# Flamingo block, eight cores: a bias taken in as a 97th row of the context product, gates loaded with the head input, epsilon written by VectorE, first softmax's inputs in another order

## The chip, the cores and the metric

The kernel runs on all 8 NeuronCores of one Trainium2 chip. Each core takes one of the 8 batch elements (128 tokens of width 128) through the whole block; the cores exchange nothing. The metric is device time in microseconds of the slowest core. The kernel before takes 44.88 us, the median of 3 runs (44.86 to 44.92).

## The reference

Per batch element, with x 128x128 and a context c of 77x128:

```python
x = x + tanh(g_xattn[0]) * L0_xattn(c, c, layernorm(x), mask, W_merge, b_merge)
x = x + tanh(g_ffn[0])   * L0_ffn(layernorm(x), ...)
x = x + tanh(g_xattn[1]) * L1_xattn(layernorm(x), c, ...)
x = x + tanh(g_ffn[1])   * L1_ffn(layernorm(x), ...)
# L0_xattn: scores = q k^T / sqrt(128); masked; att = softmax(scores); atted = (att v)^T
#           return einsum('bdl,ol->bdo', atted, W_merge) + b_merge
```

The L0 feed-forward is a causal convolution of three taps, a pointwise product with silu, a router that takes 2 of 8 experts, an RMS norm and a small gelu network. The L1 feed-forward routes each token to 8 of 64 experts and adds a shared one. The change touches the first line, with its gate, its softmax and its bias, and some orders in the second.

## The kernel before

Five engines run five lists of instructions written by hand; every dependence between them is a semaphore (`signal` and `wait` by name in `once`), and each engine works through its list in order. Nothing is looped over tiles in the first two thirds: each stage is a few whole 128x128 operations, fp32, and each fp32 product is two passes on TensorE. The last third loops over nine groups of experts (`raise_group`, `lower`).

Loads are issued by SyncE in the order head (x, its transpose, the context's transpose), gated (gates and the bias b_merge, repeated on 128 partitions), conv, expert bias, and the large ones; ScalarE issues the mask and xattn0 (W_merge transposed and the context rows).

The first stage is the softmax over 77 context rows. TensorE makes the key sums (`ksum_ps`) and the scores from raw x; VectorE corrects both for the mean (`offset`, L462; `masked`, L464), takes the maximum, scales by the reciprocal deviation that GpSimd raised (`power`, L309), ScalarE exponentiates (L376), VectorE normalises (`att_n`, L476). The merge weights are scaled by the gate on ScalarE (L373) and centred on VectorE. TensorE then makes G = att_n^T x gated_merge (77 x 130; column 128 carries an epsilon, column 129 a mean), VectorE copies it (L483), and x1 is made in PSUM as `xb` + context^T G, once upright (`x1_ps`) and once turned (`x1T_ps`). `xb` is centred x plus the gated, centred bias: ScalarE centres x (L370) and scales the bias (L374), GpSimd takes the means (L332, L334), VectorE adds (L480).

Behind that: ScalarE squares x1 (L381), GpSimd makes the reciprocal norm (L309), TensorE spreads it over a bank (L655, the rstd row), VectorE makes u (L490), TensorE the convolution (L664). Before the convolution stand four one-row products that put the expert bias into the banks (L659 to L661). `logits0_ps` and `hp_ps` share a bank; column 128 of `hp_ps` gets the epsilon of the RMS norm from a product of 1x1 (L629) ahead of the key sums.

`keep_warm(bank, n)` (L620) issues n bf16 products of constant ones, 256 columns, whose result is not read. There are 10 before the epsilon product, 3 behind it, 12 behind the scores, 4 behind the router bias, 2 before the product of the keys with the query weights (L697), and more later.

Of the kernel before, what the change touches and what calls it, by code (L numbers as in the profile page):

```python
# [9 lines left out]
ALU = mybir.AluOpType  # L10
# [3 lines left out]
P = 128  # L14
# [28 lines left out]


def flamingo_core(nc, gated_in, head_in, mask, xattn0_in, conv_in, expert_T, expert_b, ffn0_in, ff_up, xattn1_in, up_w, down_w, out):
# [16 lines left out]
    WARM_UP = 13  # L62
# [19 lines left out]
    with ExitStack() as ctx:  # L82
        def sb(name, shape, dt=F32):
            return ctx.enter_context(nc.sbuf_tensor(name, shape, dt))


        gated = sb("gated", [P, gated_in.shape[1]])
# [12 lines left out]
        def part(tile, pack, name):  # L100
            return tile[:, PACKED[pack][0][name]]

        gates, b_merge = (part(gated, "gated", n) for n in ("gates", "b_merge"))
        x_in, x_T, ctx_T = (part(head, "head", n) for n in ("x", "x_T", "ctx_T"))
        merge_T = part(xattn0, "xattn0", "merge_T")
        ctx_in = xattn0[0:LK, PACKED["xattn0"][0]["ctx"]]
# [8 lines left out]
        rms_eps_root = sb("rms_eps_root", [1, 1])  # L115
# [8 lines left out]
        merge_b = sb("merge_b", [P, D])  # L124
        merge_b_sum = sb("merge_b_sum", [P, 1])
        merge_b_mean = sb("merge_b_mean", [P, 1])
# [23 lines left out]
        G = sb("G", [LK, DX])  # L150
        xc = sb("xc", [P, D])
        xb = sb("xb", [P, DX])
# [77 lines left out]
        def sem(name):  # L230
            return ctx.enter_context(nc.semaphore(name))


        gated_loaded, head_loaded, mask_loaded, xattn0_loaded = sem("gated_loaded"), sem("head_loaded"), sem("mask_loaded"), sem("xattn0_loaded")
# [13 lines left out]
            "merge_b_mean_ready neg_mean_ready x_centred xb_ready xb_mean_ready pwk_ready ffd_ready g_norm_ready ffu_mean g_ffu_ready "  # L248
# [28 lines left out]
        @block.sync  # L277
        def _(sp):

            sp.dma_start(head[:], head_in).then_inc(head_loaded, 16)  # L280
            sp.dma_start(gated[:], gated_in).then_inc(gated_loaded, 16)
            sp.dma_start(conv[:], conv_in).then_inc(conv_loaded, 16)
            sp.dma_start(eb[0:P:P // CHUNKS, :], expert_b).then_inc(eb_loaded, 16)
            sp.dma_start(ffn0[:], ffn0_in).then_inc(ffn0_loaded, 16)
            sp.dma_start(ffu[:], ff_up).then_inc(ffu_loaded, 16)
            sp.dma_start(expT[:], expert_T).then_inc(exp_loaded, 16)
            sp.dma_start(xattn1[:], xattn1_in).then_inc(xattn1_loaded, 16)
            for cols, loaded in zip(UP_PARTS, up_loaded):
                sp.dma_start(up_sb[:, cols], up_w[:, cols]).then_inc(loaded, 16)
            sp.dma_start(down_sb[:], down_w).then_inc(down_loaded, 16)  # L290
            wait(sp, "out_ready")
            sp.dma_start(out, x_out[:]).then_inc(stored, 16)
            sp.wait_ge(stored, 16)

        @block.gpsimd
        def _(pool):
# [20 lines left out]
            g.memset(rms_eps_root[:], float(RMS_EPS * D) ** 0.5).then_inc(once["consts_ready"], 1)  # L317
# [3 lines left out]
            g.memset(xb[:, EPS_AT:MEAN_AT], float(LN_EPS * D) ** 0.5).then_inc(once["eps_ready"], 1)  # L321
# [33 lines left out]
        def _(act):  # L355
# [77 lines left out]
        def _(dve):  # L433
# [17 lines left out]
            signal(v.memset(gl_T[HID:, :], 1.0), "gl_ones_ready")  # L451

# [30 lines left out]
            signal(v.tensor_copy(G[:], G_ps), "G_copied")  # L483
# [21 lines left out]
            dve.wait_ge(once["consts_ready"], 5)  # L505
# [100 lines left out]
        def _(pe):  # L606
# [27 lines left out]
            keep_warm(5, 12)  # L634
# [6 lines left out]
            wait(pe, "xb_ready")  # L641
            wait(pe, "xb_mean_ready")
# [7 lines left out]
            product(bias_ps, pw_T, dwb, "bias_ready")  # L650
            product(logits0_ps, ones_pp[0:1, :], r0b[0:1, :], stop=False)
# [45 lines left out]
            keep_warm(2, 2)  # L697
# [133 lines left out]
```

## Time and profile before

| | |
|---|---|
| median of 3 runs | 44.88 us (44.86 to 44.92) |
| the profiled execution | 44.91 us |
| its span on the slowest core (7) | 43.1 us |
| spans of the eight cores | 42.0 to 43.1 us |
| TensorE busy, of the span | 39.2 us (91%) |
| VectorE, ScalarE, GpSimd busy | 23.0, 23.6, 10.1 us |
| the product of constant ones (L623) | 43 times, 8.6 us |

The span reaches from the first to the last instruction of a core; 1.8 us lie around it. Busy TensorE is not TensorE at its peak: a fifth of its busy time is products that nobody reads. Only the order of time, engine beside engine, tells what waits for what. All times in it are microseconds from the span's start of the core.

### The profile page before, as it was taken

The page shows a single profiled execution, that of the slowest core. Times are in us where ns is not written, and L with a number is a line of the kernel's source. Part 1 is how long each engine was busy: PE and PEld are TensorE (multiplying, and loading weights), DVE is VectorE, ACT ScalarE, POOL GpSimd, SP SyncE. Part 2 cuts the span into 40 slices and gives each one's busy share as a digit, 9 for nine tenths or more (in the row PEclk, how much of TensorE's full clock was granted, in tenths as well). Part 3 has the DMA queues.
Part 4 walks back from the last instruction along what each step waited for, and adds up shares of the span by engine and source line. Part 5 has one row for each costly group of instructions (what it writes and reads, how often), then busy time and mean ns, then how long its engine had stood idle before and what let it go on. Part 6 is the DMA issues. An engine that isn't in the chain of part 4 may idle for free.

```text
span 43.1 us, 842 instructions; the slowest of 8 cores (42.0 to 43.1 us)
## 1 busy us (share of the span) xinstructions
PE 39.2 (91%) x282; PEld 34.1 (79%) x282; DVE 23.0 (53%) x87; ACT 23.6 (55%) x59; POOL 10.1 (23%) x35
## 2 busy tenths in 40 slices
PE   2999999999999999999997899999999999999700
PEld 2758867999598858978566699979999999999500
DVE  2105486202637795365286249988999997000110
ACT  0490949427330999514999749699659791000000
POOL 3605530008700000130500074809180000000000
PEclk9999999999999999999999999999999999999999
DMA  0288798999999999999974100000000000000001
GB/s 0 41 251 110 111 204 250 288 265 299 261 276 313 342 338 332 332 339 370 291 323 201 65 0 8 0 0 0 15 0 0 0 0 0 0 0 0 0 8 53
DMA packets 1928, 6.13 MB, mean 142 GB/s; under 512 B 351, under 2 KB 1156, under 8 KB 1796
## 3 DMA queue, kind: packets, MB, share of 16 engines
q1 hardware_dynamic: 1636, 5.94, 47.3%
q10 hardware_dynamic: 288, 0.14, 1.1%
q8 instruction: 2, 0.03, 0.3%
q14 instruction: 2, 0.02, 0.1%
HBM read 6.02 MB, written 0.07 MB: 141 GB/s over the span
## 4 chain that ended last, share of the span: by engine, by line
PE 75%; DVE 9%; ACT 7%; issue 2%; POOL 1%; DVEq 0%
PE bank L610 31%; PE bank L748 17%; PE bank L623 15%; PE bank L741 8%; PE bank L680 3%; ACT L362 3%; DVE allowed L575 2%; ACT squares L381 2%; DVE gbest L570 2%; POOL rstd L309 1%; PE bank L616 1%; DVE x2c_total L556 1%; ACT att L416 1%; DVE x_out L603 1%; ACT sg L422 1%
## 5 line engine op out<-in xcount | busy, mean ns | idle before, releaser
L623 PE MATMUL bank<-const-bfloat16-1.0 128*128 128x256 bf16 x43 | 8.6, 357 | 0.8 <-PEq L823 0.8
L741 PE MATMUL bank<-x3c_T,up_sb 128*128 128x128 f32 x68 | 8.3, 276 | 0.0
L741 PEld LDWEIGHTS bank<-x3c_T,up_sb 128*128 128x128 f32 x68 | 7.9, 192 | 0.0
L748 PE MATMUL bank<-down_sb,hid 128*128 128x128 f32 x64 | 7.5, 275 | 0.0
L362 ACT ACT_TABLE_LOAD x5 | 6.4, 1283 | 1.7 <-PEq L823 1.6
L748 PEld LDWEIGHTS bank<-down_sb,hid 128*128 128x128 f32 x64 | 7.3, 192 | 0.0
L623 PEld LDWEIGHTS bank<-const-bfloat16-1.0 128*128 128x128 bf16 x43 | 5.1, 127 | 2.2 <-issue 0.7
L309 POOL TENSOR_TENSOR rstd<-ssq,neg_half 128x1 f32<-128x1 f32 x4 | 2.2, 560 | 15.7 <-ACT squares L381 15.7
L427 ACT ACTIVATE relu<-bank 128x512 f32<-128x512 f32 (+1 forms) x9 | 5.1, 568 | 1.5 <-PE bank L741 1.3
L595 DVE TENSOR_TENSOR hid<-sq,c_T 128x512 f32<-128x512 f32 x8 | 5.7, 759 | 0.2
L352 POOL TENSOR_TENSOR sq<-relu 128x512 f32<-128x512 f32 x3 | 3.1, 1040 | 2.6 <-ACT relu L427 2.6
L430 ACT ACTIVATE sq<-relu 128x512 f32<-128x512 f32 (+1 forms) x6 | 3.6, 596 | 0.2
L603 DVE SCALAR_TENSOR_TENSOR x_out<-bank,esum,x3s 128x128 f32<-128x128 f32 x1 | 0.4, 351 | 4.3 <-PE bank L748 4.3
L381 ACT ACTIVATE squares<-bank 128x129 f32<-128x129 f32 x4 | 1.1, 278 | 2.4 <-PE bank L610 2.4
L610 PE MATMUL bank<-expT,y_T 128*128 128x256 f32 x8 | 2.0, 388 | 0.0
L519 DVE TENSOR_TENSOR es_w<-es,rw 128x256 f32<-128x256 f32 x4 | 1.6, 426 | 0.1
L610 PEld LDWEIGHTS bank<-expT,y_T 128*128 128x128 f32 x8 | 1.4, 189 | 0.2
L397 ACT ACTIVATE es<-bank 128x256 f32<-128x256 f32 x4 | 1.5, 378 | 0.1
L680 PE MATMUL bank<-ident,es_w 128*128 128x128 f32 x8 | 1.5, 294 | 0.0
L454 DVE BATCH_NORM_STATS2 bn<-head 128x6 f32<-128x128 f32 x1 | 0.3, 294 | 2.1 <-DMA head<-head_in 2.1
L680 PEld LDWEIGHTS bank<-ident,es_w 128*128 128x128 f32 x8 | 0.8, 141 | 0.7 <-DVE es_w L519 0.5
L392 ACT ACTIVATE s_T<-bank,conv_bias 128x128 f32<-128x128 f32 x1 | 0.4, 367 | 1.4 <-PE bank L610 1.4
(191 smaller groups left out, 62.7 us busy)
## 6 DMA issues: line engine op xcount, KB each, us to landing
down_sb<-down_w SPq DMA_DIRECT2D x1, 2176.0 KB, 18.8
up_sb<-up_w SPq DMA_DIRECT2D x2, 768.0 KB, 12.0
up_sb<-up_w SPq DMA_DIRECT2D x1, 640.0 KB, 8.8
expT<-expert_T SPq DMA_DIRECT2D x1, 512.0 KB, 5.8
xattn<-xattn_in SPq DMA_DIRECT2D x1, 321.0 KB, 6.8
ffn<-ffn_in SPq DMA_DIRECT2D x1, 225.0 KB, 4.9
head<-head_in SPq DMA_DIRECT2D x1, 166.5 KB, 2.6
xattn<-xattn_in ACTq DMA_DIRECT2D x1, 128.0 KB, 3.4
```

Source lines behind the costliest of these rows:

```text
L309: signal(g.tensor_tensor(rstd[:, n:n + 1], var, neg_half[:], ALU.pow), rstd_name)
L352: g.tensor_tensor(sq[:, cols], relu[:, cols], relu[:, cols], ALU.mult).then_inc(squared_pool, 1)
L362: a.activation(unused[:, n:n + 1], neg_half[:], function)
L381: signal(a.activation(squares[:, n, :], src, ACT.Square, scale=scale, accum_out=ssq[:, n:n + 1]), name)
L427: a.activation(relu[:, cols], z_bank[n % Z_BANKS][:, 0:cols.stop - cols.start], ACT.Relu).then_inc(relu_done, 1)
L430: a.activation(sq[:, cols], relu[:, cols], ACT.Square).then_inc(squared_act, 1)
L595: v.tensor_tensor(hid[:, (n - 1) * GW:n * GW].rearrange("p (j t) -> p j t", t=P), sq[:, group_slice(n)].rearrange("p (j t) -> p j t", t=P) ...
L610: last = mm(dst, a_, b_, start=start, stop=stop)
L623: mm(bank[spare][:, 0:2 * P], bf16_ones[:, 0:P], bf16_ones, start=True, stop=True)
L680: last = mm(comb_ps, es_w[:, e, :], ident[:], start=e == 0, stop=e == E0 - 1, is_transpose=True)
L741: last = mm(dst, up_sb[:, at:at + P], x3c_T[:], start=True, stop=True)
L748: last = mm(routed_ps, hid[:, at:at + P], down_sb[:, SH + at:SH + at + P], start=n == 1 and j == 0, stop=n == GROUPS and j == JB - 1)
```

## The change

Four edits, which hang together.

1. The gates travel as four more columns of the head input; the DMA `gated` is gone. The bias b_merge becomes row 96 of the context rows in xattn0. ScalarE scales that one row by the gate behind the exponential, VectorE centres it into row 96 of G and writes 1.0 over the bias in the context rows, so that the product context^T G, now over 97 rows, adds it. Rows 77 to 95 of G are cleared at the start. `xb` is gone; the products take centred x (`xc`) directly.
2. The epsilon of the RMS norm is written into PSUM by a VectorE memset; the 1x1 product is gone, and the 10 + 3 warm-ups ahead of the key sums become 12 in a row. Behind the scores there are 8 for 12.
3. The negated mean is made by ScalarE. GpSimd's reciprocal deviation stands right behind the mask.
4. Two of the four expert-bias products move behind the convolution and the first router product. The two x2 products that stood there move ahead of the product of the keys with the query weights, in place of two warm-ups.

```diff
     return {
-        "gated": columns(gates=4, b_merge=D),
-        "head": columns(x=D, x_T=D, ctx_T=LK),
+        "head": columns(x=D, x_T=D, ctx_T=LK, gates=4),
...
-    WARM_UP = 13
+    WARM_UP = 12
+    BIAS_ROW = 96
...
-        ctx_in = xattn0[0:LK, PACKED["xattn0"][0]["ctx"]]
+        ctx_in = xattn0[0:BIAS_ROW + 1, PACKED["xattn0"][0]["ctx"]]
+        b_merge = xattn0[BIAS_ROW:BIAS_ROW + 1, PACKED["xattn0"][0]["ctx"]]
...
             sp.dma_start(head[:], head_in).then_inc(head_loaded, 16)
-            sp.dma_start(gated[:], gated_in).then_inc(gated_loaded, 16)
...
-            g.memset(rms_eps_root[:], float(RMS_EPS * D) ** 0.5).then_inc(once["consts_ready"], 1)
...
-            wait(pool, "ln0_mean")
-            signal(g.tensor_scalar(neg_mean[:], mv[:, 0:1], -1.0, None, ALU.mult), "neg_mean_ready")
             wait(pool, "first_const")
             power(0, var_eps[:], "ln0_var", "ln0_rstd")
-            wait(pool, "merge_b_ready")
-            signal(g.tensor_scalar(merge_b_mean[:], merge_b_sum[:], 1.0 / D, None, ALU.mult), "merge_b_mean_ready")
-            wait(pool, "merge_b_mean_ready")
-            signal(g.tensor_tensor(xb[:, MEAN_AT:], merge_b_mean[:], mv[:, 0:1], ALU.add), "xb_mean_ready")
+            wait(pool, "ln0_mean")
+            signal(g.tensor_scalar(xc[:, MEAN_AT:], mv[:, 0:1], 1.0, None, ALU.mult), "xc_mean_ready")
...
-            act.wait_ge(gated_loaded, 16)
+            act.wait_ge(head_loaded, 16)
             signal(a.activation(tg[:], gates, ACT.Tanh), "gates_ready")
-            act.wait_ge(head_loaded, 16)
+            wait(act, "ln0_mean")
+            signal(a.activation(neg_mean[:], mv[:, 0:1], ACT.Copy, scale=-1.0), "neg_mean_ready")
             wait(act, "neg_mean_ready")
-            signal(a.activation(xc[:], x_in, ACT.Identity, bias=neg_mean[:]), "x_centred")
+            signal(a.activation(xc[:, 0:D], x_in, ACT.Identity, bias=neg_mean[:]), "x_centred")
...
-            signal(a.activation(merge_b[:], b_merge, ACT.Copy, scale=tg[:, 0:1], accum_out=merge_b_sum[:]), "merge_b_ready")
             wait(act, "shifted_ready")
             signal(a.activation(att[:], shifted[:], ACT.Exp, accum_out=total[:]), "att_exp")
+            signal(a.activation(merge_b, b_merge, ACT.Copy, scale=tg[BIAS_ROW:BIAS_ROW + 1, 0:1], accum_out=merge_b_sum), "merge_b_ready")
...
+            signal(v.memset(G[2 * (P // 4):, :], 0.0), "G_pad")
+            signal(v.memset(hp_ps[:, D:], float(RMS_EPS * D) ** 0.5), "rms_eps_ready")
...
-            wait(dve, "merge_b_mean_ready")
-            wait(dve, "x_centred")
-            signal(v.scalar_tensor_tensor(xb[:, 0:D], merge_b[:], merge_b_mean[:], xc[:], ALU.subtract, ALU.add), "xb_ready")
+            wait(dve, "merge_b_ready")
+            wait(dve, "G_pad")
+            link(v.tensor_scalar(G[BIAS_ROW:, MEAN_AT:], merge_b_sum, 1.0 / D, None, ALU.mult))
+            v.tensor_scalar(G[BIAS_ROW:, 0:D], merge_b, G[BIAS_ROW:, MEAN_AT:], None, ALU.subtract).then_inc(once["b_row_ready"], 1)
+            v.memset(b_merge, 1.0).then_inc(once["b_row_ready"], 1)
...
-            keep_warm(5, WARM_UP - 3)
+            keep_warm(5, WARM_UP)
             wait(pe, "ones_ready")
-            pe.wait_ge(once["consts_ready"], 1)
-            product(hp_ps[:, D:], ones_pp[0:1, :], rms_eps_root[:])
-            keep_warm(5, 3)
             pe.wait_ge(head_loaded, 16)
...
-            keep_warm(5, 12)
+            keep_warm(5, 8)
...
-            product(x1_ps, ident[:], xb[:], stop=False)
-            product(x1T_ps, xb[:, 0:D], ident[:], stop=False)
+            product(x1_ps, ident[:], xc[:], stop=False)
+            product(x1T_ps, xc[:, 0:D], ident[:], stop=False)
             pe.wait_ge(xattn0_loaded, 16)
+            pe.wait_ge(once["b_row_ready"], 2)
             wait(pe, "G_copied")
...
+            wait(pe, "rms_eps_ready")
             product(logits0_ps, ones_pp[0:1, :], r0b[0:1, :], stop=False)
...
-            for n in range(CHUNKS):
-                row = slice(n * P // CHUNKS, n * P // CHUNKS + 1)
-                product(ez_ps[n], ones_pp[row, :], eb[row, :], stop=False)
+            for n in range(0, CHUNKS // 2):
+                expert_bias(n)
...
-            product(x2_ps, ident[:], xb[:], stop=False)
-            product(x2_ps, ctx_in, G[:], start=False, stop=False)
+            for n in range(CHUNKS // 2, CHUNKS):
+                expert_bias(n)
...
-            keep_warm(2, 2)
+            product(x2_ps, ident[:], xc[:], stop=False)
+            product(x2_ps, ctx_in, G[:], start=False, stop=False)
```

## Rows read from the trace of the kernel before

**Rows 1.** The cores: core, span in us, mean granted TensorE clock.
```profile
core 5: 42.0 us, clock 1.000
...
core 7: 43.1 us, clock 1.000
```

**Rows 2.** The chain that ended last, core 7, shares of the span by engine.
```profile
PE 75%; DVE 9%; ACT 7%; issue 2%; POOL 1%; DVEq 0%
```

**Rows 3.** TensorE in order of time, core 7: start, us, what, xcount.
```profile
0.76 2.29 PE L623 MATMUL bank<-const-bfloat16-1.0 128*128 128x256 bf16 x10 [0.76 <-PEq L823]
2.99 0.58 PE L610 MATMUL bank<-rms_eps_root,ones_pp 1*128 1x1 f32 x2
3.50 0.82 PE L623 MATMUL bank<-const-bfloat16-1.0 128*128 128x256 bf16 x3
4.12 0.55 PE L610 MATMUL bank<-head,ones_pp 128*128 128x77 f32 x2
...
4.89 2.76 PE L623 MATMUL bank<-const-bfloat16-1.0 128*128 128x256 bf16 x12
7.45 0.64 PE L610 MATMUL bank<-gated_merge,att_n 128*77 128x130 f32 x2
...
9.60 0.35 PE L610 MATMUL bank<-conv 128*128 128x1 f32 x2
...
10.20 0.62 PE L623 MATMUL bank<-const-bfloat16-1.0 128*128 128x256 bf16 x4
10.65 0.39 PE L610 MATMUL bank<-ident,rstd 128*128 128x128 f32 x2
10.96 0.71 PE L610 MATMUL bank<-eb,ones_pp 1*128 1x256 f32 x8
11.61 0.94 PE L610 MATMUL bank<-u_T,pwk 128*128 128x128 f32 x6
```

**Rows 4.** VectorE, ScalarE, GpSimd in order of time, core 7; brackets: idle before, releaser.
```profile
3.36 0.29 DVE L454 BATCH_NORM_STATS2 bn<-head 128x6 f32<-128x128 f32 x1 [2.10 <-DMA head<-head_in]
...
3.62 0.44 POOL L326 TENSOR_SCALAR mask_add<-mask_in 128x77 f32<-128x77 uint8 x1 [1.70 <-DMA mask_in<-mask_tok]
...
4.70 0.30 DVE L462 SCALAR_TENSOR_TENSOR offset<-bank,mv,mask_add 128x77 f32<-128x77 f32 x1 [0.64 <-PE bank L610]
...
5.15 0.38 ACT L374 ACTIVATE merge_b<-gated,tg 128x128 f32<-128x128 f32 x1
...
6.55 1.28 ACT L362 ACT_TABLE_LOAD   x1
...
6.76 0.26 DVE L476 TENSOR_SCALAR att_n<-att,inv_total 128x77 f32<-128x77 f32 x1
...
9.41 0.28 ACT L381 ACTIVATE squares<-bank 128x129 f32<-128x129 f32 x1 [1.37 <-PE bank L610]
...
9.86 0.58 POOL L309 TENSOR_TENSOR rstd<-ssq,neg_half 128x1 f32<-128x1 f32 x1 [3.65 <-ACT squares L381]
...
11.07 0.29 DVE L490 TENSOR_TENSOR u_T<-x_T,bank 128x128 f32<-128x128 f32 x1 [0.94 <-PE bank L610]
```

**Rows 5.** The same on core 5, the fastest.
```profile
4.77 1.51 PE L623 MATMUL bank<-const-bfloat16-1.0 128*128 128x256 bf16 x12
...
6.60 0.26 DVE L476 TENSOR_SCALAR att_n<-att,inv_total 128x77 f32<-128x77 f32 x1
...
7.01 0.42 PE L610 MATMUL bank<-gated_merge,att_n 128*77 128x130 f32 x2 [0.74 <-DVE att_n L476]
...
9.47 0.49 PE L610 MATMUL bank<-ident,rstd 128*128 128x128 f32 x2
```

**Rows 6.** TensorE in order of time, core 7, about the keys' product.
```profile
18.40 0.38 PE L623 MATMUL bank<-const-bfloat16-1.0 128*128 128x256 bf16 x2
...
18.62 0.64 PE L610 MATMUL bank<-KT,xattn 128*128 128x77 f32 x4
...
19.10 0.27 PE L616 MATMUL bank<-ident,gelu_in 128*32 128x128 f32 x1
```

More of the change, by code:

```diff
@@ L42, in layout, with flamingo_core @@
     }
-def flamingo_core(nc, gated_in, head_in, mask, xattn0_in, conv_in, expert_T, expert_b, ffn0_in, ff_up, xattn1_in, up_w, down_w, out):
+def flamingo_core(nc, head_in, mask, xattn0_in, conv_in, expert_T, expert_b, ffn0_in, ff_up, xattn1_in, up_w, down_w, out):
     D = P
@@ L84, in sb @@
             return ctx.enter_context(nc.sbuf_tensor(name, shape, dt))
-        gated = sb("gated", [P, gated_in.shape[1]])
         head = sb("head", [P, head_in.shape[1]])
@@ L101, in part @@
             return tile[:, PACKED[pack][0][name]]
-        gates, b_merge = (part(gated, "gated", n) for n in ("gates", "b_merge"))
-        x_in, x_T, ctx_T = (part(head, "head", n) for n in ("x", "x_T", "ctx_T"))
+        x_in, x_T, ctx_T, gates = (part(head, "head", n) for n in ("x", "x_T", "ctx_T", "gates"))
         merge_T = part(xattn0, "xattn0", "merge_T")
-        ctx_in = xattn0[0:LK, PACKED["xattn0"][0]["ctx"]]
+        ctx_in = xattn0[0:BIAS_ROW + 1, PACKED["xattn0"][0]["ctx"]]
+        b_merge = xattn0[BIAS_ROW:BIAS_ROW + 1, PACKED["xattn0"][0]["ctx"]]
         pw_T, dwk, dwb, pwb, r0_T, r0b = (part(conv, "conv", n) for n in ("pw_T", "dwk", "dwb", "pwb", "r0_T", "r0b"))
@@ L114, in flamingo_core @@
         ident = sb("ident", [P, P])
-        rms_eps_root = sb("rms_eps_root", [1, 1])
         neg_half = sb("neg_half", [P, 1])
@@ L123, in flamingo_core @@
         gated_merge = sb("gated_merge", [P, DX])
-        merge_b = sb("merge_b", [P, D])
-        merge_b_sum = sb("merge_b_sum", [P, 1])
-        merge_b_mean = sb("merge_b_mean", [P, 1])
+        merge_b = sb("merge_b", [P, D])[BIAS_ROW:BIAS_ROW + 1, :]
+        merge_b_sum = sb("merge_b_sum", [P, 1])[BIAS_ROW:BIAS_ROW + 1, :]
         g_norm = sb("g_norm", [P, D])
@@ L149, in flamingo_core @@
         att_n = sb("att_n", [P, LK])
-        G = sb("G", [LK, DX])
-        xc = sb("xc", [P, D])
-        xb = sb("xb", [P, DX])
+        G = sb("G", [BIAS_ROW + 1, DX])
+        xc = sb("xc", [P, DX])
         KT = sb("KT", [P, LK])
@@ L231, in sem @@
             return ctx.enter_context(nc.semaphore(name))
-        gated_loaded, head_loaded, mask_loaded, xattn0_loaded = sem("gated_loaded"), sem("head_loaded"), sem("mask_loaded"), sem("xattn0_loaded")
+        head_loaded, mask_loaded, xattn0_loaded = sem("head_loaded"), sem("mask_loaded"), sem("xattn0_loaded")
         conv_loaded, ffn0_loaded, xattn1_loaded = sem("conv_loaded"), sem("ffn0_loaded"), sem("xattn1_loaded")
@@ L247, in flamingo_core @@
             "first_const ones_ready gl_ones_ready ident_ready consts_ready eps_ready uT_pad mask_ready gates_ready merge_scaled merge_gated merge_b_ready "
-            "merge_b_mean_ready neg_mean_ready x_centred xb_ready xb_mean_ready pwk_ready ffd_ready g_norm_ready ffu_mean g_ffu_ready "
+            "G_pad rms_eps_ready b_row_ready neg_mean_ready x_centred xc_mean_ready pwk_ready ffd_ready g_norm_ready ffu_mean g_ffu_ready "
             "ksum_done scores_done scores_read ln0_stats ln0_mean ln0_var ln0_rstd shifted_ready att_exp att_ready KT_done V_done KT_copied V_mean "
@@ L320, in _ @@
             g.memset(u_T[:, 0:KD - 1], 0.0).then_inc(once["uT_pad"], 1)
-            g.memset(xb[:, EPS_AT:MEAN_AT], float(LN_EPS * D) ** 0.5).then_inc(once["eps_ready"], 1)
+            g.memset(xc[:, EPS_AT:MEAN_AT], float(LN_EPS * D) ** 0.5).then_inc(once["eps_ready"], 1)
             for tile in (gated_merge, gh, g_ffu, V_c):
@@ L504, in _ @@
             wait(dve, "logits0_done")
-            dve.wait_ge(once["consts_ready"], 5)
+            dve.wait_ge(once["consts_ready"], 4)
             mark(v.max(top0[:, 0:8], logits0_ps))
@@ L623, in keep_warm, with expert_bias @@
                     mm(bank[spare][:, 0:2 * P], bf16_ones[:, 0:P], bf16_ones, start=True, stop=True)
-            keep_warm(5, WARM_UP - 3)
+            def expert_bias(n):
+                row = slice(n * P // CHUNKS, n * P // CHUNKS + 1)
+                product(ez_ps[n], ones_pp[row, :], eb[row, :], stop=False)
+            keep_warm(5, WARM_UP)
             wait(pe, "ones_ready")
-            pe.wait_ge(once["consts_ready"], 1)
-            product(hp_ps[:, D:], ones_pp[0:1, :], rms_eps_root[:])
-            keep_warm(5, 3)
             pe.wait_ge(head_loaded, 16)
@@ L640, in _ @@
             wait(pe, "ident_ready")
-            wait(pe, "xb_ready")
-            wait(pe, "xb_mean_ready")
-            product(x1_ps, ident[:], xb[:], stop=False)
-            product(x1T_ps, xb[:, 0:D], ident[:], stop=False)
+            wait(pe, "x_centred")
+            wait(pe, "xc_mean_ready")
+            product(x1_ps, ident[:], xc[:], stop=False)
+            product(x1T_ps, xc[:, 0:D], ident[:], stop=False)
             pe.wait_ge(xattn0_loaded, 16)
+            pe.wait_ge(once["b_row_ready"], 2)
             wait(pe, "G_copied")
@@ L813 @@
         x, c = g["x"][b], g["ctx_1024"][b]
-        ctx_rows = _np.concatenate([c, _np.zeros((P - LK, D), c.dtype)])
+        ctx_rows = _np.zeros((P, D), c.dtype)
+        ctx_rows[0:LK], ctx_rows[96] = c, g["L0_xattn_b_merge"]
         maps = {
-            "gated_in": pack("gated", {"gates": row(gates), "b_merge": row(g["L0_xattn_b_merge"])}),
-            "head_in": pack("head", {"x": x, "x_T": x.T, "ctx_T": c.T}),
+            "head_in": pack("head", {"x": x, "x_T": x.T, "ctx_T": c.T, "gates": row(gates)}),
             "mask_tok": g["mask_BxSxS2_bk1"][b],
```

2 lines of the change are left out of this document (1 added, 1 removed).

## The prediction

> **What bounds the kernel now.** I read the cores first, then the chain of waits, then the order of time of the slowest core, and beside it that of the fastest. The spans of the eight cores run from 42.0 to 43.1 us [rows 1], although all run one program; the metric is the slowest, core 7, and the reader is to look for what core 7 does otherwise than core 5. The chain of waits gives TensorE 75% [rows 2], which misleads in the first 10 us: much of that is the warm-up product, a bf16 matmul of constant ones that nobody reads. So this part is read in the order of time. On core 7 twelve warm-ups start at 4.89 us and the next product starts at 7.45 [rows 3], 0.213 us for 256 columns, which is 1.2 GHz. Between 10.20 and 10.65 four of them take 0.45 us [rows 3], 0.11 each, which is 2.4 GHz. On core 5 the twelve show 1.51 us in all [rows 5]: it already has 2.4 GHz at 4.8 us. The product that spreads the reciprocal norm (rstd row, L655) starts at 10.65 us on core 7 and at 9.47 on core 5 [rows 3, 5]. That difference of 1.18 us is about the whole difference of the two spans, 1.1 us. So the slowest core is the one whose clock comes last, and there the early path is TensorE's own queue, in order: the context product G at 7.45, four more products of two passes, 2.15 us to the bias product at 9.60, that and the router bias 0.60 us, four warm-ups, the rstd row [rows 3].
>
> **The sum is made on core 7.** The profiled execution took 44.91 us, with a span of 43.1 and 1.8 around it; the median of the runs is 44.88, so I take 0.03 off at the end.
>
> **Epsilon written by VectorE, and no small product ahead of the scores.** Now ten warm-ups, a two-pass product of 1x1 at 2.99, three warm-ups from 3.50, and only then the key sums at 4.12 [rows 3]. The head input is there by 3.36 [rows 4]. After: twelve warm-ups at 0.213 from 0.76 end at 3.3, so the wait for the head input sets the start, about 3.4. That is 0.7 earlier, of which I take back 0.1: the two passes that start from an idle array, those of the 1x1 product, lie 0.51 us before what follows them, more than two passes of a running stream (0.43) [rows 3]. So 0.60. VectorE's offset (4.70) moves to 4.10; the mask on GpSimd is ready at 3.62 + 0.44 = 4.06 [rows 4], just in time, and that is the limit of this gain. Its bounds: 0.4 for a core whose head input comes 0.2 later, 0.7 if the array starts at once. The two new memsets on VectorE stand ahead of its wait for the head input, 2.1 us idle [rows 4], and are covered by it.
>
> **The softmax's inputs.** From the offset at 4.70 to the end of the normalised attention at 6.76 + 0.26 = 7.02 [rows 4] nothing is changed, so it ends at 6.42. The gates now come with the head input: the tanh, centring and merge scale on ScalarE are ready earlier, but none of them is the last thing before the attention. The negated mean moves from GpSimd to ScalarE, one 128x1 operation of about 0.2 us, ahead of the merge scale, which has until 6 us.
>
> **Fewer warm-ups behind the scores, 8 for 12.** They start at 4.28 and end 8 x 0.213 later, at 5.98. Now the twelve end at 7.45, 0.43 after the attention (7.02): on core 7 they hold G back, on core 5 they don't, where G starts 0.15 after the attention's end and after 0.74 us of idle [rows 5]. After, TensorE stands idle from 5.98 to 6.42 + 0.14 = 6.56, and G starts 0.89 earlier than at 7.45.
>
> **Bias as a 97th row.** Gone are the addition of the bias to centred x on VectorE, the two small GpSimd operations before it, and the bias scaling in ScalarE's row of four early operations. Put in: the same scaling on one partition behind the exponential (0.38 us and its accumulator, the price of the full tile [rows 4]), two VectorE operations and a memset for the row. Waiting behind the new wait on VectorE stands the copy of G. ScalarE ends the row's part near 6.3, VectorE the rest near 7.0, and G's result comes at 7.2 on a slow clock, 7.0 on a fast one. So it costs nothing, with the G product as its cover; without that cover it is 0.3. ScalarE's table load, 6.55 to 7.83 now, ends in the same place after (0.5 earlier attention, 0.5 of new work), ahead of the squares, now at 9.41 [rows 4], then at 8.5. 97 rows for 77 leave the columns alone: nothing.
>
> **To the rstd row.** At 1.2 GHz from 6.56: 2.15 to 8.71, 0.60 to 9.31, four warm-ups 0.85 to 10.16. The value itself is there sooner: squares at 8.5, then 0.45 and 0.58 for GpSimd's power (9.86 + 0.58 against 9.41 [rows 4]) give 9.6. So most of what G won (0.89) is lost to the four warm-ups, which run at 1.2 GHz where they ran at 2.4. The row starts at 10.15 for 10.65: 0.50 gained. The bounds: 0.3 if its own passes are slow too, 0.65 if the clock rises as soon as at 9.6, where core 7 got it before.
>
> **Half of the expert bias moved.** Eight passes with the expert bias lie from 10.96 to 11.61, while their follower, the convolution product, has its input at 11.07 + 0.29 = 11.36 [rows 3, 4]. With half of them ahead it starts at 11.42: 0.19 gained, 0.1 at least. The other half lies behind it, under ScalarE's silu, where the two x2 products lay; the same engine time, hidden.
>
> **The x2 products moved.** They take the place of two warm-ups before the product of the keys. A product of two passes is as long as two warm-ups (0.43 against 2 x 0.213 [rows 3]), so on the fast clock 0.22 is added (two warm-ups, 18.40 to 18.62 [rows 6]). The gelu transpose at 19.10 follows at once behind the keys' four passes, so up to 0.22 comes onto the path; behind it stands a wait for the gated h, which swallows part. I take 0.10, bounds 0 and 0.22.
>
> **DMA queue.** One issue less on SyncE, 64 KB less; the later loads start some 0.4 earlier and none is waited for. Nothing.
>
> Sum: -0.50 - 0.19 + 0.10 = -0.59 us, 44.91 - 0.59 - 0.03 = 44.3 us. Its own range is 44.0 to 44.6.
>
> **Rule and row on the clock.** The rows show that the same instructions bring 2.4 GHz at 4.8 us on one core and only behind 9.6 on another, and that an idle stretch and the 1x1 product lie ahead on both. The Trainium skill, "TensorE: Matmul & The Clock Gate", section "Part 1: The HAM clock gate", has the array start at the low rate until sustained activity frees it, at a moment that varies from run to run. By that rule the new 0.58 us of idle array can put off the rise, which speaks against this change; by the rows alone the time would stay at the sum above. It is the third rival.
>
> **Rivals.** First, all cores get 2.4 GHz early. For it: the idle gap around the 1x1 product is gone, and core 5 got there even with it [rows 5]. Against it: the new gap before G. Then G at 6.56 plus core 5's 2.46 from G to the rstd row gives 9.02, 1.63 before 10.65; with 0.09 as above and some 0.1 for a late head input it is 43.3 to 43.5 us.
> Second, little of it arrives: the mask or the head input comes later than on core 7 now, or the x2 products take their full 0.22 and the four slow warm-ups eat the rest (0.25 - 0.1 + 0.2 the other way). That gives 44.7 to 44.9. That the change doesn't do what it says belongs here: if another wait than the epsilon product holds the key sums at 4.12, the 0.60 goes.
> Third, slower: the 0.58 us of idle array between the last of the 8 warm-ups and G, followed by the bias products with their one and eight columns, keeps a core at 1.2 GHz until past the convolution. Price: the rstd row's second pass 0.2, the six passes of the convolution at 0.213 instead of 0.11, 0.6, the expert bias 0.1, against -0.59: +0.3, 45.2 us. It decides from the point where the slowest core has no 2.4 GHz by about 11 us. For it: core 7 stayed at 1.2 GHz for 9.6 us although its warm-ups lay denser than they will. Against it: from G to the end of the x1 products the array is full.
>
> **How the numbers follow.** The forecast 0.48 (44.0 to 44.6), early clock 0.20, little arrives 0.12, slower 0.20. A difference of 0.2% is about what a measurement of this kernel can tell from none: 44.79 to 44.97 is the same. Of the second rival 0.10 lies in there and 0.02 below. Faster 0.70, same 0.10, slower 0.20. The range is 43.4 to 45.1: it leaves out the lowest part of the early clock and the upper part of the slower case.
>
> **What would show it.** Key sums at 3.4 and the offset at 4.1; the attention's end at 6.4; G within 0.15 of it behind an idle TensorE; squares at 8.5 on a slow core; the rstd row at 10.15 there and near 9.0 on cores with an early clock; 0.35 instead of 0.53 between u and the convolution on the quiet cores; the gelu transpose 0.1 to 0.2 later behind its input. It is wrong if the slowest core is no longer one with a late clock, or if its clock comes behind 10.5.

## The result, and the profile after

The kernel after takes 43.64 us (median of 4 executions) against 44.87 for the kernel before beside it. The ratio of undisturbed executions is 0.9717 (0.9686 to 0.9748), 1.27 us less; forecast were 44.3 us and 0.57 less. Undisturbed means that the execution lies near the fastest of its kernel and that no pair of neighbouring cores has a lower granted clock (a mean of 0.93, which the kernel before has as well; in the traces of e7 and e10 it is 0.81 from about 28 us on). The four executions are 43.54, 43.56, 43.73 and 48.91 us. The last can't be left out of the story: seven of its cores end at 41.5 to 41.9 us and one at 47.1. Two later measurements of the same kernel have medians of 49.10 and 46.91 us. What makes such a core is the second half of this text.

The profiled execution took 43.56 us with a span of 41.8 on core 3, now the slowest. The cores of after answer to [rows 1]:

```profile
core 0: 41.6 us, clock 1.000
...
core 3: 41.8 us, clock 1.000
...
core 5: 41.6 us, clock 1.000
...
core 7: 41.6 us, clock 0.997
```

They lie within 0.2 us of each other, where they lay within 1.1. The chain by engine, page of after, answers to [rows 2]; TensorE's share falls by 6 points:

```profile
PE 69%; DVE 12%; ACT 8%; issue 3%; POOL 1%; DVEq 0%
```

TensorE in order of time, kernel after, core 3, answers to [rows 3]:

```profile
0.76 2.72 PE L618 MATMUL bank<-const-bfloat16-1.0 128*128 128x256 bf16 x12 [0.76 <-PEq L822]
3.43 0.68 PE L605 MATMUL bank<-head,ones_pp 128*128 128x77 f32 x2
...
4.33 1.14 PE L618 MATMUL bank<-const-bfloat16-1.0 128*128 128x256 bf16 x8
6.61 0.42 PE L605 MATMUL bank<-gated_merge,att_n 128*77 128x130 f32 x2 [1.15 <-DVE att_n L469]
...
9.17 0.49 PE L605 MATMUL bank<-ident,rstd 128*128 128x128 f32 x2
9.59 0.70 PE L605 MATMUL bank<-eb,ones_pp 1*128 1x256 f32 x4
10.22 0.94 PE L605 MATMUL bank<-u_T,pwk 128*128 128x128 f32 x6
...
11.21 0.70 PE L605 MATMUL bank<-eb,ones_pp 1*128 1x256 f32 x4
11.84 0.39 PE L605 MATMUL bank<-conv,s_T 128*128 128x8 f32 x2
```

The eight warm-ups take 1.14 us in all, so the clock is at 2.4 GHz by then. This is the row to see: on core 7 before, the twelve ran to their end at 1.2 GHz [rows 3]. The other engines on the same core, answering to [rows 4]:

```profile
4.14 0.30 DVE L455 SCALAR_TENSOR_TENSOR offset<-bank,mv,mask_add 128x77 f32<-128x77 f32 x1
...
5.99 0.40 ACT L367 ACTIVATE merge_b<-xattn,tg 1x128 f32<-1x128 f32 x1
...
6.20 0.26 DVE L469 TENSOR_SCALAR att_n<-att,inv_total 128x77 f32<-128x77 f32 x1
...
6.96 0.17 DVE L475 MEMSET xattn<- 1x128 f32 x1
...
7.15 0.29 DVE L478 COPY G<-bank 77x130 f32<-77x130 f32 x1
...
9.69 0.29 DVE L485 TENSOR_TENSOR u_T<-x_T,bank 128x128 f32<-128x128 f32 x1 [1.09 <-PE bank L605]
```

From core 7 before to core 3 after: keys 4.12 to 3.43, attention's end 7.02 to 6.46, G 7.45 to 6.61, rstd row 10.65 to 9.17, span 43.1 to 41.8. All of the gain is there at the rstd row (1.48); behind it a little is given back.

### The profile page after: what moved, and what is told of

It is laid out like the page before. It is cut to its first block, busy times and chain, and to the rows that moved or that the text cites. A ratio compares the mean times of both kernels' runs of the same rounds, so it can differ in the third digit from the quotient of the medians.

```text
span 41.8 us, 824 instructions; the slowest of 8 cores (41.6 to 41.8 us)
## 1 busy us (share of the span) xinstructions
PE 36.7 (88%) x273; PEld 31.5 (76%) x273; DVE 23.5 (56%) x91; ACT 23.9 (57%) x60; POOL 9.6 (23%) x32
## 4 chain that ended last, share of the span: by engine, by line
PE 69%; DVE 12%; ACT 8%; issue 3%; POOL 1%; DVEq 0%
PE bank L605 31%; PE bank L747 17%; PE bank L740 9%; PE bank L618 8%; PE bank L678 3%; ACT L352 3%; DVE allowed L570 2%; ACT squares L372 2%; DVE gbest L565 2%; POOL rstd L304 1%; PE bank L611 1%; ACT att L366 1%; DVE x2c_total L551 1%; ACT att L407 1%; DVE x_out L598 1%
## 5 line engine op out<-in xcount | busy, mean ns | idle before, releaser
L618 PE MATMUL bank<-const-bfloat16-1.0 128*128 128x256 bf16 x36 | 6.2, 324 | 0.8 <-PEq L822 0.8
L618 PEld LDWEIGHTS bank<-const-bfloat16-1.0 128*128 128x128 bf16 x36 | 4.0, 120 | 1.7 <-issue 0.7
L605 PE MATMUL bank<-eb,ones_pp 1*128 1x256 f32 x8 | 1.4, 426 | 0.0
```

Source lines behind the costliest of these rows:

```text
L605: last = mm(dst, a_, b_, start=start, stop=stop)
L618: mm(bank[spare][:, 0:2 * P], bf16_ones[:, 0:P], bf16_ones, start=True, stop=True)
```

## The experiments

Each is given by its difference to the kernel it starts from. Times are medians beside the kernel before on the same chip. One core sets the time of an execution, so cores are counted too. "Late" is a core that ends at 45.5 us or more (the kernel before has none in 464 cores). "Fell back" is one below that with a mean granted clock of 0.95 to 0.97; the profiled ones (e4 core 3, e0 core 4, e10 core 0) have 0.50 from between 12 and 13 us to about 16. "Low" is one at 0.94 or less: in the kernel before these are the neighbouring pairs at 0.93, in e8 they are longer falls (0.92), and four in e12 are lower than any core of before (0.87 to 0.90).

| kernel | executions, us | cores | late | fell back | low | rest, median span |
|---|---|---|---|---|---|---|
| before, four chips | 44.51 to 47.10 | 464 | 0 | 0 | 68 | 42.3 to 42.4 |
| after, first measurement | 43.54 to 48.91 | 32 | 1 | 0 | 0 | 41.6 |
| e0, after again | 48.92 to 51.04 | 56 | 11 | 8 | 2 | 41.7 |
| e0c, after, third | 43.62 to 48.91 | 32 | 2 | 4 | 0 | 41.7 |
| e1, epsilon only | 44.05 to 49.15 | 32 | 1 | 0 | 0 | 41.9 |
| e2, epsilon product back | 44.65 to 51.78 | 80 | 8 | 0 | 2 | 42.3 |
| e3, 8 warm-ups only | 49.09 to 49.26 | 32 | 9 | 0 | 2 | 42.2 |
| e4, after with 12 | 43.78 to 45.80 | 32 | 0 | 4 | 2 | 41.8 |
| e4b, the same again | 44.29 to 47.62 | 104 | 3 | 10 | 13 | 41.8 |
| e5, expert bias undone | 43.72 to 51.08 | 104 | 8 | 12 | 4 | 41.7 |
| e6, x2 undone | 44.03 to 49.90 | 48 | 3 | 4 | 0 | 42.1 |
| e7, bias and gates only | 46.14 to 47.08 | 48 | 0 | 0 | 16 | 42.3 |
| e8, bias for warm-ups | 45.90 to 49.20 | 48 | 7 | 17 | 24 | none |
| e10, gated load back | 48.38 to 51.66 | 32 | 11 | 2 | 2 | 41.7 |
| e12, dense | 43.64 to 46.97 | 48 | 0 | 0 | 8 | 41.7 |
| e12b, dense again | 43.69 to 44.82 | 48 | 0 | 0 | 0 | 41.7 |
| e13, dense less three | 43.86 to 45.09 | 32 | 0 | 4 | 0 | 41.7 |

**Where the gain comes from.** Theory A: the 1x1 product kept the slowest core at 1.2 GHz. Theory B: the gain is the shorter queue and the earlier keys. e1 is the kernel before with edit 2's first half:

```diff
-            keep_warm(5, WARM_UP - 3)
+            keep_warm(5, WARM_UP)          # 12
             wait(pe, "ones_ready")
-            pe.wait_ge(once["consts_ready"], 1)
-            product(hp_ps[:, D:], ones_pp[0:1, :], rms_eps_root[:])
-            keep_warm(5, 3)
...
+            signal(v.memset(hp_ps[:, D:], float(RMS_EPS * D) ** 0.5), "rms_eps_ready")
```

> The kernel before with one edit: epsilon by a VectorE memset, 12 warm-ups in a row ahead of the key sums, and still 12 behind the scores. Theory A (the 1x1 product broke the dense start and kept the clock at 1.2 GHz): every core shows 2.4 GHz by about 6.5 us, G starts near 6.6 us, all spans lie within 0.4 us, and the time is near that of the kernel after, 43.5 to 43.7 us. Theory B (the gain is the shorter queue ahead of G and the earlier key sums, the clock came early by chance): the slowest core still has a late clock, the spans spread by 1 us, and the time is 44.2 to 44.4 us.

Ratio 0.9883 (0.9801 to 0.9965), median 44.72 us: neither range is met. The median core gains 0.4 us (41.9 for 42.3), and six cores of the profiled execution start the rstd row at 8.95 to 9.37. But the slowest core of an execution often still has a late clock. TensorE in order of time, e1, core 6:

```profile
2.64 0.84 PE L622 MATMUL bank<-const-bfloat16-1.0 128*128 128x256 bf16 x3
3.94 0.68 PE L609 MATMUL bank<-head,ones_pp 128*128 128x77 f32 x2 [0.46 <-DMA head<-head_in]
...
4.84 2.76 PE L622 MATMUL bank<-const-bfloat16-1.0 128*128 128x256 bf16 x12
7.41 0.64 PE L609 MATMUL bank<-gated_merge,att_n 128*77 128x130 f32 x2
7.84 0.45 PE L609 MATMUL bank<-xb,ident 128*128 128x130 f32 x2
```

Here the head input came late, the array was idle for 0.46 us, and 2.4 GHz came only at 8 us. One core of this execution (core 3, its array idle for 0.30 us before the keys) ends at 47.4 us. So A's mechanism, without its promise for every core.

e2 is the kernel after with the 1x1 product back:

```diff
-            keep_warm(5, WARM_UP)
+            keep_warm(5, WARM_UP - 3)      # 10
             wait(pe, "ones_ready")
+            pe.wait_ge(once["consts_ready"], 1)
+            product(hp_ps[:, D:], ones_pp[0:1, :], rms_eps_root[:])
+            keep_warm(5, 3)
```

> The kernel after with the 1x1 epsilon product back between 10 and 3 warm-ups, all else as after (8 warm-ups behind the scores). Theory A: the clock is late again on some cores and the new idle stretch before G puts it off further, so the time is 44.9 to 45.6 us, no better than before. Theory B: the key sums are 0.6 us later but the shorter queue stays, 44.1 to 44.3 us.

Undisturbed executions: ratio 0.9972 (0.9933 to 1.0011), 44.65 to 44.68 us; with the late cores the median is 49.48. All other edits together are worth 0.1 to 0.2 us without this one. Theory B (44.1 to 44.3) falls; theory A has the order right, but its range (44.9 to 45.6) is missed too. Between e2 and the kernel after lie 1.1 us, between the kernel before and e1 0.5: most of the gain needs this edit, and it gives its full worth only with the others.

The pitch of the products shows the same in the profiled executions. In the four with the 1x1 product (before, e2, e3, e7) 13 of 32 cores are still at 1.2 GHz at 8 us; in the thirteen without it 9 of 104. Whether it is the small product itself, the gaps around it or the later keys that puts off the rise was not tried apart.

e7 leaves of the change only the bias row, the gates and the negated mean; shown is its difference to the kernel after, in part:

```diff
-            keep_warm(5, WARM_UP)
+            keep_warm(5, WARM_UP - 3)      # and the 1x1 product, 3 more, as before
-            keep_warm(5, 8)
+            keep_warm(5, 12)               # expert bias and x2 products where they were
```

> The kernel before with the bias as a 97th row, the gates in the head input and the negated mean on ScalarE, but the epsilon product, the 12 warm-ups behind the scores, the expert bias and the x2 products as before. My prediction gave these edits nothing. Expected: G starts where it did (7.0 to 7.45 us by the clock of the core), spans 42.0 to 43.1, time within 0.1 us of before, 44.8 to 45.0. If the missing addition on VectorE or the missing load are worth something, 0.1 to 0.3 us less.

Low pairs of cores are common in both kernels on its chip (before 46.29 us there, e7 46.84, each of its executions with such a pair), so the expected 44.8 to 45.0 us can't be judged. The spans of its other cores, 42.0 to 43.3 with a median of 42.3, are those of before, as expected. Its trace shows one cost that I had put at nothing. VectorE on core 0 of e7:

```profile
7.03 0.28 DVE L475 TENSOR_SCALAR G<-merge_b,G 1x128 f32<-1x128 f32 x1
...
7.29 0.17 DVE L476 MEMSET xattn<- 1x128 f32 x1
...
7.48 0.29 DVE L479 COPY G<-bank 77x130 f32<-77x130 f32 x1
```

The copy of G follows the memset at once, 0.54 us after G began at 6.94; in the kernel after it is 0.54 too (6.61 to 7.15). On core 5 before, where VectorE was free, it was 0.45 (7.01 to 7.46). The bias row costs 0.09 us on a core with the fast clock.

**What makes a late core.** e3 is the kernel before with one number changed:

```diff
-            keep_warm(5, 12)
+            keep_warm(5, 8)
```

> The kernel before with 8 warm-ups behind the scores instead of 12 and nothing else. Theory A: G starts at 7.1 instead of 7.45 us on a slow core, but the array is idle for 0.6 us ahead of it, the clock is no earlier and the four warm-ups behind the router bias run at 1.2 GHz: 44.7 to 45.3 us. Theory B: 0.4 us gained by the shorter queue, 44.5 us.

Ratio 1.0969 (1.0933 to 1.1004): 49.11 us, every execution with one to three cores at 47.3 to 47.5. Both theories miss. TensorE on core 0 of e3:

```profile
4.89 1.91 PE L623 MATMUL bank<-const-bfloat16-1.0 128*128 128x256 bf16 x8
7.17 0.69 PE L610 MATMUL bank<-gated_merge,att_n 128*77 128x130 f32 x2 [0.37 <-DVE att_n L476]
...
10.24 1.03 PE L623 MATMUL bank<-const-bfloat16-1.0 128*128 128x256 bf16 x4
11.07 0.63 PE L610 MATMUL bank<-ident,rstd 128*128 128x128 f32 x2
```

G does start 0.28 earlier than at 7.45, but the four warm-ups at 10.24 are at 1.2 GHz, and the clock stays there: single passes of 128 columns are at 0.213 us until 19.6 us. The same in the kernel after, e0c, core 6:

```profile
4.21 1.91 PE L618 MATMUL bank<-const-bfloat16-1.0 128*128 128x256 bf16 x8
6.49 0.69 PE L605 MATMUL bank<-gated_merge,att_n 128*77 128x130 f32 x2 [0.37 <-DVE att_n L469]
...
8.69 0.42 PE L605 MATMUL bank<-conv 128*128 128x1 f32 x2
...
9.57 1.03 PE L618 MATMUL bank<-const-bfloat16-1.0 128*128 128x256 bf16 x4
10.40 0.63 PE L605 MATMUL bank<-ident,rstd 128*128 128x128 f32 x2
10.96 1.22 PE L605 MATMUL bank<-eb,ones_pp 1*128 1x256 f32 x4
12.11 1.65 PE L605 MATMUL bank<-u_T,pwk 128*128 128x128 f32 x6
...
15.52 3.76 PE L605 MATMUL bank<-expT,y_T 128*128 128x256 f32 x8
```

and its neighbour in the same execution, core 1, whose keys start 0.02 us later:

```profile
4.23 1.49 PE L618 MATMUL bank<-const-bfloat16-1.0 128*128 128x256 bf16 x8
6.51 0.42 PE L605 MATMUL bank<-gated_merge,att_n 128*77 128x130 f32 x2 [0.79 <-DVE att_n L469]
...
9.07 0.49 PE L605 MATMUL bank<-ident,rstd 128*128 128x128 f32 x2
```

One instruction stream at the same times, and one core has 2.4 GHz during the eight warm-ups, the other not before 20 us, with spans of 41.7 and 47.1. There is a second way to such a core: e0, core 7, has 2.4 GHz in its eight warm-ups, stands idle for 1.49 us, and loses it.

```profile
4.22 1.06 PE L618 MATMUL bank<-const-bfloat16-1.0 128*128 128x256 bf16 x8
6.76 0.58 PE L605 MATMUL bank<-gated_merge,att_n 128*77 128x130 f32 x2 [1.49 <-DVE att_n L469]
```

Stretches of the same core: from:to, length, TensorE busy (instructions), granted clock, DMA share, GB/s:

```profile
5.50:6.75 1.25, 0.00 (x0) 1.00 0.77 180
...
7.00:8.00 1.00, 1.00 (x7) 0.50 0.66 103
...
18.00:20.00 2.00, 2.00 (x8) 0.50 1.05 313
```

It ends at 47.3 us. Three of the 14 late cores of the kernel after have its mean granted clock of 0.86, eight have 1.00 like core 6 of e0c. Which core it hits differs from execution to execution, and the order of the work sets the odds. e4 turns the number the other way in the kernel after:

```diff
-            keep_warm(5, 8)
+            keep_warm(5, 12)
```

> The kernel after with 12 warm-ups behind the scores instead of 8. Theory A: the clock is at 2.4 GHz by then on nearly all cores, 12 warm-ups end by 5.9 us, ahead of the attention at 6.4, and nothing changes: 43.5 to 43.7 us, and a core whose clock is late is rarer. Theory B: the queue holds G back as before, 43.9 to 44.1 us.

> The kernel after with 12 warm-ups behind the scores, again, beside the version above on one chip, for counts. Expected: spans of 41.5 to 42.0 us, no core at 47 us, and about 1 core in 6 that falls back to 1.2 GHz for a while at about 12 us and ends at 43 to 44 us.

Together 3 late cores in 136, against 14 in 120 for the kernel after and 9 in 32 for e3; the three end at 45.5 to 45.8 at a granted clock of 0.90, none near 47. Over all runs, the kernels with 8 warm-ups at this place have 60 late cores in 464, those with 12, the kernel before among them, 4 in 808. So most late cores come from the eight and the idle stretch behind them; the number of warm-ups and the length of the stretch were not tried apart. On a core with an early clock 8 for 12 gains 0.1 us at most (median span 41.7 for 41.8): the warm-ups have ended, or nearly, when the attention is ready.

The time is not what was expected of e4 (43.5 to 43.7): one execution is at 43.78, the median 45.19, and e4b has 45.67 beside 46.29 and an undisturbed ratio of 0.9962 (0.9881 to 1.0042). That loss against after comes from cores that fell back and from a few whose clock rose late (core 7 of e4b's profiled execution, 42.5 us, behind 8 us). 14 of 136 fell back, 12 of 120 in the kernel after: the fall at 12 us is another matter than the late cores, and the warm-ups behind the scores don't touch it.

e0 and e0c are the unchanged kernel after:

> The kernel after, unchanged, beside the next three on one chip. Theory A: 43.5 to 43.8 us where every core gets 2.4 GHz by 6.5 us; a core that doesn't ends at 47 us or more, so an execution now and then lies at 49 us. Theory B says nothing of such executions.

> The kernel after, a third time, beside the two below on one chip. Cores near 47 us: 1 of 32 the first time, 11 of 56 the second. If the idle stretch behind 8 warm-ups does it, some again, 2 to 6 of 32, and most executions end at 48.9 us or more; the other cores at 41.5 to 42.0.

e0: 49.10 us, ratio 1.0937 (1.0884 to 1.0990), each of 7 executions with a late core. e0c: 46.91 us, 43.62 at best, 2 late cores as expected, but only one of four executions at 48.9. The first measurement was a lucky one: 1 late core in 32.

e10 puts the separate load of gates and bias back (66 KB behind the head input; the gates are taken from it):

> The kernel after with the separate load of gates and repeated bias back (66 KB behind the head input), the gates taken from it. If this load slows the head input, the first VectorE operation starts at 3.5 us or later on some cores instead of 3.1 to 3.4, all that follows with it, and undisturbed spans reach 42.1 us. If not, spans are those of after, 41.5 to 41.9. On cores that stay at 1.2 GHz until about 20 us: as after, 1 in 10 to 1 in 30.

Head input used at 3.16 to 3.47 us, spans of the other cores with a median of 41.7: the load had not held the head input back, and its absence is worth nothing that shows. Late were 11 of 32, more than expected (1 in 10 to 1 in 30). Whether the load has a part in that was not tried apart from the chip.

**The moved products.** e5 puts all expert-bias products ahead of the convolution, e6 the x2 products back:

```diff
-            for n in range(0, CHUNKS // 2):
+            for n in range(CHUNKS):
                 expert_bias(n)
...
-            for n in range(CHUNKS // 2, CHUNKS):
-                expert_bias(n)
```

> The kernel after with all four expert-bias products ahead of the convolution again. Theory of the prediction: pw starts 0.2 us later, so 0.2 us slower than after. Theory from the trace of after: two of these products take 0.62 us where four took 0.65, so pw starts at the same time, and the router's first product no longer waits behind the other two: the maximum (MAX8) comes 0.2 us earlier, of which the expert products, running beside it, leave 0 to 0.05 us at the end. Time equal to after or 0.05 below.

```diff
             for n in range(CHUNKS // 2, CHUNKS):
                 expert_bias(n)
+            product(x2_ps, ident[:], xc[:], stop=False)
+            product(x2_ps, ctx_in, G[:], start=False, stop=False)
...
-            product(x2_ps, ident[:], xc[:], stop=False)
-            product(x2_ps, ctx_in, G[:], start=False, stop=False)
+            keep_warm(2, 2)
```

> The kernel after with the two x2 products back behind the router product (after the second half of the expert bias) and two warm-ups in their place. Theory of the prediction: the gelu transpose comes 0.15 us earlier, 0.1 us of it at the end. Theory from the trace: the second scores start 3.34 us after the key product in both kernels, so nothing at that place; but behind the expert bias the x2 products now hold back the router's first product for another 0.4 us, so 0.1 to 0.4 us slower than after.

All engines in order of time, e5, core 5:

```profile
9.57 0.71 PE L605 MATMUL bank<-eb,ones_pp 1*128 1x256 f32 x8
9.68 0.29 DVE L485 TENSOR_TENSOR u_T<-x_T,bank 128x128 f32<-128x128 f32 x1 [1.09 <-PE bank L605]
...
10.21 0.94 PE L605 MATMUL bank<-u_T,pwk 128*128 128x128 f32 x6
...
11.19 0.37 ACT L383 ACTIVATE s_T<-bank,conv_bias 128x128 f32<-128x128 f32 x1 [1.58 <-PE bank L605]
...
12.03 0.17 DVE L501 MAX8 top<-bank 128x8 f32<-128x8 f32 x1 [0.15 <-PE bank L605]
```

Eight passes here take 0.64 us to the convolution, four in the kernel after 0.63 (9.59 to 10.22): products on different rows of the array run beside each other, the two passes of one do not. So the convolution starts 0.53 us behind u in both. The second pair stands between silu (ready at 11.56) and the router's first product (11.84) in the kernel after; in e5 that product waits for silu alone, and the maximum comes 0.84 us behind silu's start instead of 1.07 (11.19 to 12.26). The expert products beside it swallow most: from the rstd row to the keys' product of the second attention it is 7.15 us in e5, 7.20 after. Edit 4's first half costs 0.05 us, and e5 gives it back; its 104 cores have the median of after, 41.7. Its time, 45.04 us, is set by late and fallen cores.

e6: ratio 0.9841 (0.9789 to 0.9894), the best executions at 44.03 us, the median span 42.1, 0.4 above after. The x2 products behind the second pair hold the router's last product back to 3.22 us behind the rstd row, 2.67 in the kernel after. The second theory holds. The gelu transpose does come 0.15 us nearer to the key product (1.41 for 1.56), but the second scores follow 3.34 us behind the key product in both kernels, so the move costs nothing at its new place.

e8 puts all four expert-bias products where the four warm-ups ahead of the rstd row were (the convolution's bias column in another bank):

```diff
-            keep_warm(4, 4)
+            for n in range(CHUNKS):
+                expert_bias(n)
+            wait(pe, "conv_bias_ready")
             wait(pe, "ln1_rstd")
```

> A better order, if the reading is right: the kernel after with all four expert-bias products where the four warm-ups behind the router bias were (ahead of the rstd row; the convolution's bias column in another bank), none behind. The row still starts with its input, pw starts 0.37 us after u instead of 0.53, the maximum another 0.2 us earlier. Expected 0.2 us below after, 43.3 to 43.5 us. If the dense warm-ups at that place were needed to hold the clock, it would be slower instead, 44 us or more.

48.31 us; 41 of 48 cores fell (17 back for a while, 24 low) and 7 were late. The order did what was meant: the convolution starts at 10.09, 0.93 behind the row for 1.05. Then the clock goes. Stretches of e8, core 1: from:to, length, TensorE busy (instructions), granted clock, DMA share, GB/s:

```profile
10.00:12.00 2.00, 1.54 (x11) 0.95 0.88 275
12.00:13.00 1.00, 1.00 (x3) 0.50 0.96 313
...
14.00:15.00 1.00, 1.00 (x4) 0.50 1.06 295
15.00:16.00 1.00, 1.00 (x8) 0.88 1.07 340
16.00:17.00 1.00, 0.72 (x7) 1.00 0.99 341
```

It had 2.4 GHz, lost it just before 12 us, and has it again within the stretch from 15. Four warm-ups that nobody reads, removed from a place where they cost no time, cost 1.3 to 3.1 us on the cores that fell (43.0 to 44.8 us). On the same chip e5, which has them, has 12 of 104 that fell back and 4 low ones. What makes a core of the kernel after fall stays open: e2 has the two expert-bias pairs at the same places, and none of its 80 cores fell back.

**A version without late cores.** e12 is e5 with 12 warm-ups behind the scores and three more behind the router product, on a bank that nobody uses there; e13 is the same without the three.

```diff
-            keep_warm(5, 8)
+            keep_warm(5, 12)
...
             product(logits0_ps, u_T[:, KD - 1:], r0_T, start=False, stop=False)
+            keep_warm(5, 3)
```

> A version meant to keep what after gains without its losses: after with 12 warm-ups behind the scores, all four expert-bias products ahead of the convolution, and three warm-ups behind the router product where the array waits for silu. Expected: no core stays at 1.2 GHz until 20 us (spans of 47), and fewer fall back to 1.2 GHz at 12 us (spans of 43.2) than in the kernel after with 12 warm-ups alone. Undisturbed spans 41.6 to 42.0, 43.6 to 43.8 us. If one-row products and gaps are not what lets the clock fall, as many fall as there.

> The dense version again (12 warm-ups behind the scores, all expert bias ahead of the convolution, three warm-ups behind the router product). If it keeps the clock: no core near 47 us, at most 1 core in 6 that falls back, fast executions at 43.5 to 43.9 us, faster than before by 2% or more.

> The dense version without its three warm-ups behind the router product. If the gap there lets the clock fall back at about 12 us, more cores than in the dense version end at 43 to 45 us, 1 in 4 or more; if that gap is harmless, as many as there. Undisturbed spans are the same, 41.5 to 42.0 us.

e12: 44.79 us beside 46.29, ratio 0.9745 (0.9688 to 0.9802). e12b: 43.80 beside 44.85, ratio 0.9761 (0.9710 to 0.9812), so a gain of 2% is likely and not settled. No late core in 96; the fastest execution is 43.64 us, that of after 43.54. The cores of e12b's profiled execution end at 41.6 to 42.0 us, all with a granted clock of 1.000.

On its own chip it beats both kernels by medians: 43.80 against 44.85 (before) and 46.91 (after). e13 has 4 of 32 that fell back and a median of 44.95 us beside it, where e12b has 0 of 48; expected were 1 in 4 or more. That speaks for the three warm-ups. e12, on the chip with many low pairs, has none at 0.95 to 0.97, but its four cores at 0.87 to 0.90 may have had both losses, so the numbers are too small to settle it.

## Why the prediction was wrong, step by step

**Right.** The keys, forecast 3.4, measured 3.27 to 3.43; the offset, 4.10 and 3.93 to 4.14 with the mask just ahead; the attention's end, 6.42 and 6.46; G 0.84 earlier for 0.89, and 0.15 behind the attention after an idle array; nothing for the DMA (e10); the 1.8 us around the span.

**The step that failed is "To the rstd row".** I took 2.15 us at 1.2 GHz from G, then 0.60 and four slow warm-ups of 0.85, and put the row at 10.15. No core of the profiled execution is there; all eight start the row at 8.94 to 9.17, and the term of -0.50 measured -1.48. That was my first rival, 43.3 to 43.5 us, with a chance of 0.20; measured 43.54 to 43.73. The sign that I had named came too: the slowest core is no longer one with a late clock, but core 3, whose keys start last (3.43). In the sum, core 7's 1.48 us at the row are 0.56 from the attention, 1.02 from the clock (the 1.18 between cores 7 and 5 [rows 3, 5], less 0.16 by which core 5's attention was already earlier), less 0.09 for the bias row. The clock's 1.02 were in my sum as nearly nothing. I had looked at the removal of the 1x1 product as time on the queue, 0.60, and not asked what a full array from 0.76 on does to the rate. e2 shows that this is where the gain hangs: with the 1x1 product back, 1.1 of the 1.27 us go.

**The third rival had the right mechanism and the wrong size.** It names the idle array between the eight warm-ups and G, and a core kept at 1.2 GHz past the convolution, for +0.3 us. The mechanism is what e3, e4 and the counts show (and e0, core 7, where the clock was there and went); the price is +4 us against before and more than 5 against an early clock, because the rate doesn't come back behind the convolution but at 19.6 us (e3) to 20.3 us (e0c, core 6), and all of the experts' products run at half of it. Its path at 1.2 GHz is what I worked out, with one term too small: the bias products took 0.88 us (8.69 to 9.57), not 0.60, as core 7 before had its fast clock already there. The row stands at 10.40 where I put 10.15.

Beside this, my middle case, a core slow to 10 us and then fast, is rare in the kernel after: of 120 cores, 14 are late and only 5 end between 42.0 and 43.0 with the full granted clock. So executions without and with a late core lie at 43.6 and near 49 us. The range, 43.4 to 45.1, holds the first alone, and it is luck that the first measurement had its median there: those of the two later ones, 49.10 and 46.91, lie outside.

**The Trainium skill**, "TensorE: Matmul & The Clock Gate", section "Part 1: The HAM clock gate", has sustained activity free the clock at a moment that varies from run to run. The trace agrees that the moment varies, here from core to core (cores 1 and 6 of e0c); but core 6 was busy for 15.6 of the 16 us from 4 us on and had the fast clock only at 20.3. The page also puts the ramp at under 1% of a typical kernel's span; here a missed rise is 5.4 of 41.7 us, 13%, and the measurement decides.

**Sizes of the other terms.** Expert bias: forecast -0.19, measured +0.05 (e5); I had divided 0.65 us by two, while two products take 0.63. x2: forecast +0.10 with bounds 0 and 0.22, measured 0 (e6), as its delay of 0.15 at the gelu transpose is gone at the second scores. Bias row: forecast 0, measured +0.09 where the clock is fast; I had VectorE free at 7.0 and G at 7.0, a tie, and it was the memset that came last. 12 to 8 warm-ups: forecast part of the 0.89 at G; worth 0.3 us on a slow core (7.45 to 7.17 in e3), 0.1 at most on a fast one (e4), and the cause of the late cores.

## What to carry to other kernels

When cores that run one program have different spans, look first for the column pitch of a repeated matmul on each of them: the slowest core's rate may be the bound, and an edit that looks like 0.6 us of queue can be worth more (here 1.1 us, from e2 to the kernel after). Then ask of each filler product, and of each idle stretch in the first ten microseconds, what the clock does without it, and judge an order by counts of cores over many executions: a median of four executions called this kernel 2.7% faster, a median of seven 9% slower. Halving a group of products that run side by side on different rows of the array saves nothing.

## What the runs showed of the hardware that was not expected

A core can miss the rise to 2.4 GHz and stay at 1.2 for the first 20 us, with TensorE busy nearly all the time, while its neighbour has it from 5 us on with the same stream (e0c, 47.1 and 41.7 us). It can have 2.4 GHz in the warm-ups at 4.2 us, lose it at 6.9 us after 1.49 us without work, and not have it back by 20 us although it is busy from there on (e0, core 7). A core can also lose it at 10 to 12 us when small products of one row stand where dense ones stood, and get it back between 15 and 18 us (e8, spans of 43.0 to 44.8).

The granted clock of a profile doesn't show the first kind: core 6 of e0c has a mean of 1.000 with 47.1 us, while its passes say 1.2 GHz until 20.3 us. The other two kinds, which had the fast clock first, it shows as 0.50. Only the pitch of known matmuls tells all of them.
